# Self-attention of a decoder layer rebuilt around row and column groups of the TensorE array

**Trace summary.** The page is one execution under the profiler, slowest core; times in us unless marked ns, Lnnn a source line. Parts: engine busy times, 40 slices in busy tenths (PEclk is TensorE's granted clock), DMA queues, the critical chain, the costliest instruction groups (busy, mean ns, idle before and its releaser), DMA issues. The chain is left out here.

```text
span 1011.7 us, 15673 instructions
## 1 busy us (share of the span) xinstructions
PE 983.9 (97%) x5096; PEld 806.0 (80%) x5096; DVE 592.7 (59%) x973; ACT 429.5 (42%) x1239; POOL 381.9 (38%) x375
## 2 busy tenths in 40 slices
PE   5999999989999999999999999999999989999998
PEld 3777777877888888888888888888888768888787
DVE  3766666636776676666766657667666873343100
ACT  2777777751532533533533433533432543333100
POOL 6422222253652642642642633634523422222200
PEclk8999999989999999999999999999999999999999
DMA  6000000211120210210210210200200112222001
GB/s 202 13 11 11 11 10 10 63 52 52 41 61 5 63 43 0 73 31 0 73 31 0 73 31 0 81 23 13 80 0 1 33 32 70 65 71 67 11 32 42
DMA packets 49954, 39.98 MB, mean 40 GB/s; under 512 B 4128, under 2 KB 40096, under 8 KB 49920
## 3 DMA queue, kind: packets, MB, share of 16 engines
q1 hardware_dynamic: 49536, 38.48, 12.9%
q0 software_dynamic: 384, 1.05, 0.4%
HBM read 37.43 MB, written 2.10 MB: 39 GB/s over the span
## 5 line engine op out<-in xcount | busy, mean ns | idle before, releaser
L617 PE MATMUL bank<-cross_wo_hl,cross_outT_hl 128*128 128x512 f32 x768 | 191.7, 398 | 1.0 <-POOL cross_wo_hl L611 0.6
L617 PE MATMUL bank<-hsT_hl,cross_wqkv_hl 128*128 128x512 f32 x768 | 188.2, 394 | 0.0
L617 PEld LDWEIGHTS bank<-cross_wo_hl,cross_outT_hl 128*128 128x128 f32 x768 | 143.1, 188 | 35.5 <-POOL cross_wo_hl L611 1.6
L617 PEld LDWEIGHTS bank<-hsT_hl,cross_wqkv_hl 128*128 128x128 f32 x768 | 141.9, 188 | 29.3
L932 ACT ACTIVATE cross_scores<-cross_scores,cross_negmax 128x128 f32<-128x128 f32 x256 | 99.8, 391 | 127.2 <-DVE cross_negmax L870 127.2
L792 POOL TENSOR_TENSOR cross_qT<-rotated,rotated_other_half 128x512 f32<-128x512 f32 x64 | 82.8, 1293 | 161.9 <-DVE rotated_other_half L834 161.9
L617 PE MATMUL bank<-hsT_hl,ff_gate_upT_hl 128*128 128x512 f32 (+1 forms) x528 | 120.4, 390 | 2.7 <-DVE ff_gate_upT_hl L1134 2.7
L617 PEld LDWEIGHTS bank<-hsT_hl,ff_gate_upT_hl 128*128 128x128 f32 (+1 forms) x528 | 97.7, 185 | 25.0 <-DVE ff_gate_upT_hl L1134 3.1
L942 ACT CAST cross_outT_hl<-bank 128x512 fp32r<-128x512 f32 x64 | 37.1, 580 | 143.4 <-PE bank L617 142.5
L832 DVE TENSOR_TENSOR rotated<-bank,cosT 128x512 f32<-128x512 f32 x80 | 55.2, 691 | 71.3 <-PE bank L617 71.1
L617 PE MATMUL bank<-ctxT_hl,cross_wqkv_hl 128*128 128x512 f32 x384 | 94.3, 394 | 1.1 <-PEq L74 1.1
(11 more groups left out here) (115 smaller groups left out, 1534.9 us busy)
## 6 DMA issues: line engine op xcount, KB each, us to landing
staged_rows<-in_wq SPq DMA_DIRECT2D x32, 256.0 KB, 2.9
staged_rows<-in_wo SPq DMA_DIRECT2D x32, 256.0 KB, 2.7
staged_rows<-in_wg SPq DMA_DIRECT2D x10, 256.0 KB, 2.9
staged_rows<-in_wu SPq DMA_DIRECT2D x10, 256.0 KB, 2.9
staged_rows<-in_wd SPq DMA_DIRECT2D x10, 256.0 KB, 2.8
ctx_tok<-in_ctx SPq DMA_DIRECT2D x8, 256.0 KB, 2.6
staged_rows<-in_wk SPq DMA_DIRECT2D x8, 256.0 KB, 3.1
staged_rows<-in_wv SPq DMA_DIRECT2D x8, 256.0 KB, 3.1
```

The source lines that it names most:

```text
L617: i = nc.tensor.matmul(out, stationary[:, a], moving[:, b], start=(first and k == 0), stop=(last and k == 2))
```

**Old kernel.**

| | us |
|---|---|
| median of 3 runs | 1014.11 |
| lowest, highest | 1013.4, 1018.02 |
| the profiled execution | 1013.56, span 1011.7 |

**Task.**

```python
def _L0_attn_ref(hidden_states, Wq, Wkv, Wo):      # 32 heads of 16, one shared key and value head
    b, s, h = hidden_states.shape                  # 8, 128, 512
    q = (hidden_states @ Wq).reshape(b, s, 32, 16)
    kv = hidden_states @ Wkv                       # Wkv is 512 x 32
    k, v = (kv[..., :16], kv[..., 16:])
    scores = jnp.einsum('bqhd,bkd->bhqk', q, k) * 16 ** -0.5
    bias = slopes[:, None, None] * (pos[None, None, :] - pos[None, :, None])   # alibi
    scores = jnp.where(causal[None, None], scores + bias[None], -jnp.inf)
    attn = jax.nn.softmax(scores, axis=-1)
    out = jnp.einsum('bhqk,bkd->bqhd', attn, v).reshape(b, s, h)
    return out @ Wo

x = x + _L0_attn_ref(_layernorm(x), L0_attn_Wq, L0_attn_Wkv, L0_attn_Wo)
x = x + _L0_xattn_ref(_layernorm(x), ctx_4096, ctx_4096, ...)   # 32 heads of 128, 8 key and value heads
x = x + _L0_ffn_ref(_layernorm(x), W_gate, W_up, W_down)        # 512 -> 1376 -> 512, silu
```

**Change tried.** Only self-attention is rewritten.

- Queries are made transposed, from split (high and low fp32r) weights and split normalised rows, 256 columns at a time for two sequences; the query transposes are gone. Keys are made the same way for two sequences. The output product uses split fp32r operands, three products instead of one fp32 product.
- Scores of eight heads (an octet) are four fp32 matmuls with 32 rows of depth and 256 columns, each in its own row group of the array and its own PSUM bank.
- The values and ones (32 columns) are the weights, and the transposed probabilities of four heads (512 columns) stream past them, fp32, four such matmuls in four column groups of one PSUM bank. The result is copied out by ScalarE and transposed back by TensorE before it is normalised.
- Transposed probabilities have one PSUM bank instead of two; the scores have four, and four slots in SBUF.
- The alibi biases are made by ScalarE. The low halves of the weights and of the context are made by GpSimd.
- The rotary tables have a buffer of their own, are fetched from step 19 and transposed within the last two sequences. TensorE does 24 transposes of the identity at the start.
- Loops are unrolled.

```diff
+OCTETS = HEADS // 8
+SLOTS1 = 4
+WARM = 24
...
-    SC, TB, OB, G = ps[0:2], ps[2:4], ps[4:6], ps[6:8]
-    x, hsT, ctxT = m["x"], m["hsT_hl"], m["ctxT_hl"]
+    SC, TB, ON, G0, G1 = ps[0:4], ps[4], ps[5], ps[6], ps[7]
+    x, hsT, ctxT, w = m["x"], m["hsT_hl"], m["ctxT_hl"], m["wqkv_hl"]
...
+        wo = sb("self_wo_hl", [P, 2, KT, DM], F32R)
...
+        qT = sb("self_qT", [P, 2, KT, 2 * P])
+        kT = sb("self_kT_8_times", [P, 2 * P])
+        kexp = sb("self_k_by_head", [P, 2, 2, P])
+        v = sb("self_v_and_ones", [P, 2, 2 * HD1])
+        S = sb("self_scores", [P, SLOTS1, QUAD, P])
+        negmax = sb("self_negmax", [P, SLOTS1, QUAD])
+        PT = sb("self_probsT", [P, HALF, QUAD * P])
+        oT = sb("self_outT", [P, QUAD * P])
...
+            def keys_by_head(s):
+                pool.wait_ge(sem["kT"], s // 2 + 1)
+                if s >= 2:
+                    pool.wait_ge(sem["scores1"], OCTETS * (s - 1))
+                nc.gpsimd.tensor_tensor(kexp[:, s % 2], kT[:, (s % 2) * P:(s % 2 + 1) * P].unsqueeze(1).to_broadcast([P, 2, P]),
+                                        head_of_row.unsqueeze(2).to_broadcast([P, 2, P]), ALU.mult).then_inc(sem["kexp"], 1)
+            def w_low(t, dst, src):
+                pool.wait_ge(sem["w1_high"], t + 3)
+                nc.gpsimd.tensor_tensor(dst[1], src, dst[0].bitcast(F32), ALU.subtract).then_inc(sem["w1_low"], 1)
...
-            for h in range(HEADS):
-                nc.gpsimd.tensor_scalar(bias[:, h, :], rel[:], slopes[h], None, ALU.mult).then_inc(sem["bias"], 1)
...
+                if 2 <= u < 2 + KT:
+                    wo_low(u - 2)
...
+            def bias_scores(n):
+                i = n % 2
+                dve.wait_ge(sem["scores1"], n // 2 + 1)
+                if n >= SLOTS1:
+                    dve.wait_ge(sem["probs_transposed1"], n - SLOTS1 + 1)
+                dve.wait_ge(sem["bias"], QUAD * (min(n, STEPS - 1) + 1))
+                nc.vector.tensor_tensor(S[:, n % SLOTS1].rearrange("p (i a) k -> p i (a k)", i=2), m["psum"][:, 2 * i:2 * i + 2, 0:2 * P],
+                                        bias[:, QUAD * (n % STEPS):QUAD * (n % STEPS) + QUAD, :].rearrange("p (i a) k -> p i (a k)", i=2),
+                                        ALU.add).then_inc(sem["biased1"], 1)
+            def max_of(n):
+                dve.wait_ge(sem["biased1"], n + 1)
+                nc.vector.tensor_reduce(negmax[:, n % SLOTS1, :], S[:, n % SLOTS1], AX.X, ALU.max, negate=True).then_inc(sem["max1"], 1)
...
+            def make_bias(first, last):
+                if first == 0:
+                    act.wait_ge(sem["consts_loaded"], 16)
+                for h in range(first, last):
+                    nc.scalar.mul(bias[:, h, :], rel, slopes[h]).then_inc(sem["bias"], 1)
...
+            def copy_probsT(n):
+                act.wait_ge(sem["probs_transposed1"], n + 1)
+                if n >= HALF:
+                    act.wait_ge(sem["pv1"], n // HALF)
+                nc.scalar.copy(PT[:, n % HALF], TB[:]).then_inc(sem["probsT1"], 1)
+            def exp_of(n):
+                act.wait_ge(sem["max1"], n + 1)
+                for j in range(QUAD):
+                    e = nc.scalar.activation(S[:, n % SLOTS1, j, :], S[:, n % SLOTS1, j, :], ACT.Exp, bias=negmax[:, n % SLOTS1, j:j + 1])
+                e.then_inc(sem["exp1"], 1)
+            def copy_outT(k):
+                act.wait_ge(sem["pv1"], k + 1)
+                if k >= 1:
+                    act.wait_ge(sem["outT_turned1"], k)
+                nc.scalar.copy(oT[:], ON[:]).then_inc(sem["outT1"], 1)
...
+            make_bias(0, QUAD)
+            act.wait_ge(sem["wkv1_loaded"], 16)
+            nc.scalar.copy(w[:, 4, 0].rearrange("p t (r d) -> p t r d", r=8), wkv[:, :, 0:HD1].unsqueeze(2).to_broadcast([P, KT, 8, HD1])).then_inc(sem["w1_high"], 1)
+            nc.scalar.copy(wv[:, :, 0:HD1], wkv[:, :, HD1:2 * HD1]).then_inc(sem["w1_high"], 1)
+            wq_high(0)
+            xnT_high(0, G0)
+            xnT_high(1, G1)
+            wq_high(1)
+            make_bias(QUAD, 2 * QUAD)
+            copy_k(0, TB)
+            copy_q(0, ON)
+            wq_high(2)
+            wq_high(3)
+            make_bias(2 * QUAD, 3 * QUAD)
+            for u in range(OCTETS * SEQS):
+                b, o = u // OCTETS, u % OCTETS
+                more = b + 2 - b % 2 < SEQS
+                c = b // 2 + 1
+                if u >= 1:
+                    copy_probsT(2 * u - 2)
+                if u >= 3 and u % 2 == 1:
+                    copy_outT((u - 3) // 2)
+                if o == 0 and b >= 3:
+                    hs_high(b - 3)
+                if o == 3 and b >= 1:
+                    attnT_high(b - 1)
+                exp_of(2 * u)
+                if u == 0:
+                    copy_q(1, G0)
+                    make_bias(3 * QUAD, 4 * QUAD)
+                if o == 1 and b % 2 == 0 and more:
+                    xnT_high(b + 2, G1)
+                    xnT_high(b + 3, G0)
...
+                if u in (25, 26, 29, 30):
+                    copy_tables({25: 0, 26: 1, 29: 2, 30: 3}[u])
+                if u >= 1:
+                    copy_probsT(2 * u - 1)
+                exp_of(2 * u + 1)
+                if u == 0:
+                    copy_q(2, G1)
+                    copy_q(3, G0)
+                if u <= 1:
+                    make_bias(4 * QUAD + 2 * QUAD * u, 6 * QUAD + 2 * QUAD * u)
+                if 1 <= u < 1 + KT:
+                    wo_high(u - 1)
+                if o == 0:
+                    ctx_high(b)
+                if u - 24 in range(PIECES):
+                    piece_high(nc, act, m, sem, (u - 24) % SLOTS, (u - 24) // SLOTS + 1, w[:, u - 24])
...
+            def q_product(i, bank):
+                c, j = i // KT, i % KT
+                pe.wait_ge(sem["w1_low"], j + 1)
+                pe.wait_ge(sem["xnT_low"], 2 * c + 2)
+                for t in range(KT):
+                    e = products(nc, bank[:, 0:2 * P], w[:, j, :, t], hsT[:, :, t, 2 * c * P:2 * (c + 1) * P], t == 0, t == KT - 1)
+                e.then_inc(sem["q1"], 1)
+            def k_product(c, bank):
+                pe.wait_ge(sem["wkv1_low"], 1)
+                pe.wait_ge(sem["xnT_low"], 2 * c + 2)
+                for t in range(KT):
+                    e = products(nc, bank[:, 0:2 * P], w[:, 4, :, t], hsT[:, :, t, 2 * c * P:2 * (c + 1) * P], t == 0, t == KT - 1)
+                e.then_inc(sem["k1"], 1)
+            def v_product(b):
+                pe.wait_ge(sem["wkv1_low"], 2)
+                pe.wait_ge(sem["xnT_low"], b + 1)
+                for t in range(KT):
+                    nc.tensor.matmul(G0[:, 0:2 * HD1], block_of(hsT[:, 0, t], b), wv[:, t, 0:2 * HD1], start=(t == 0), stop=False)
+                    e = nc.tensor.matmul(G0[:, HD1:2 * HD1], block_of(hsT[:, 1, t], b), wv[:, t, 0:HD1], start=False, stop=(t == KT - 1))
+                e.then_inc(sem["v1"], 1)
+            def scores(u):
+                b, o = u // OCTETS, u % OCTETS
+                pe.wait_ge(sem["qT"], KT * (b // 2) + o + 1)
+                pe.wait_ge(sem["kexp"], b + 1)
+                if u >= 1:
+                    pe.wait_ge(sem["biased1"], 2 * u)
+                for i in range(HALF):
+                    e = nc.tensor.matmul(SC[i][:, 0:2 * P], qT[32 * i:32 * i + 32, b // 2 % 2, o, (b % 2) * P:(b % 2 + 1) * P],
+                                         kexp[32 * i:32 * i + 32, b % 2].rearrange("p a k -> p (a k)"), start=True, stop=True)
+                e.then_inc(sem["scores1"], 1)
+            def turn_probs(n):
+                pe.wait_ge(sem["exp1"], n + 1)
+                if n >= 1:
+                    pe.wait_ge(sem["probsT1"], n)
+                for j in range(QUAD):
+                    i = nc.tensor.transpose(TB[:, j * P:(j + 1) * P], S[:, n % SLOTS1, j, :], ident[:])
+                i.then_inc(sem["probs_transposed1"], 1)
+            def weighted_sums(k):
+                pe.wait_ge(sem["probsT1"], HALF * (k + 1))
+                pe.wait_ge(sem["v"], k // 2 + 1)
+                if k >= 1:
+                    pe.wait_ge(sem["attn"], k)
+                for c in range(HALF):
+                    e = nc.tensor.matmul(ON[32 * c:32 * c + 32, :], v[:, k // 2 % 2, :], PT[:, c, :], start=True, stop=True)
+                e.then_inc(sem["pv1"], 1)
+            def turn_outT(k):
+                pe.wait_ge(sem["outT1"], k + 1)
+                transpose4(ON, oT, "outT_turned1")
...
+            def out_product(b, tiles):
+                pe.wait_ge(sem["attnT_low"], b + 1)
+                pe.wait_ge(sem["w1_low"], 2 * KT)
                 for t in tiles:
+                    for k, (i, j) in enumerate(((0, 0), (0, 1), (1, 0))):
+                        e = nc.tensor.matmul(G0[:], attnT(i, b)[:, t], wo[:, j, t], start=(t == 0 and k == 0), stop=(t == KT - 1 and k == 2))
...
+            for i in range(WARM):
+                nc.tensor.transpose(SC[i % 2][:, 0:P], ident[:], ident[:])
```

(217 more changed lines are left out.)

518 lines of the change are left out of this document (169 added, 349 removed).

**Effect.** Run time went down by 4.2%.

| kernel | median us (lowest to highest) | ratio to before, 95% interval |
|---|---|---|
| before | 1014.11 (1013.4 to 1018.02) | |
| changed | 973.16 (971.74 to 973.7) | 0.9583 (0.9542 to 0.9624) |

The change saves 41 us. The forecast was 977 us with a range of 962 to 995.

A forecast was written before the change was run, and what follows sets the result against it. The prediction took ScalarE, tied to TensorE by the single transpose bank, as the new limit at 21.2 us a sequence. Its terms, 29 - 3 + 11 = 37 us saved, gave 977 us, range 962 to 995.

The forecast's parts named there:

- The strongest counter-case: Self-attention: row and column groups run one after another, TensorE needs 27 us a sequence, kernel about 1024 us; slower overall 0.06.
- the sum for the rest of TensorE: Self-attention on TensorE: projections and everything besides scores, probability transposes, value products and turning back, 8.4 us a sequence.
- Overlap of the groups: Self-attention scores: four fp32 products of 256 columns per octet take 0.6 us if row groups overlap, 2.4 a sequence.
- TensorE no longer the limit: Self-attention: TensorE's work sums to 17.4 us a sequence, so another engine becomes the limit.
- ScalarE sets the pace: Self-attention: exponentials 10.2, eight copies 4.7, other copies near 4, sum 19 us; with one transpose bank 21.2 a sequence.
- the 29 of the sum: First to last exponentials: eight sequences at 21.2 us instead of 24.8 save about 29 us.
- The start: Before and around the first exponentials: they come at 17 instead of 21.61, but ScalarE's biases cost about 8: loss of 3.
- The tail: Last exponentials to first cross-attention product: 5 us instead of 15.8, with table transposes earlier; a gain of 11.

**Why the prediction was right, and where its steps missed.**

- **The outcome.** The forecast was 37 us saved, 977 us. It was 41 us, 973.16. The main cause is that the four score matmuls of eight heads, each on 32 rows of the array, and the four value matmuls, each on 32 columns, run at the same time. With both made to follow one another the kernel took 1049.06 us, 76 more, and was 3.6% slower than before. With the score matmuls alone made to follow one another it took 1010.45 us, 37 more. Not all of this is overlap: both kernels also had a lower granted clock. From sequences at full clock alone the overlap is worth an estimated 70 us for both sets (8.8 a sequence) and 32 us for the scores (4.0 a sequence). In the trace four score matmuls take 0.64 us together against 1.92 one after another, and four value matmuls 0.99 us against 3.43. The new form without any overlap is a loss: scores of eight heads take 1.92 us where the old form took 1.08, value products of sixteen heads 3.43 plus about 0.6 for turning the output back, where it took 3.2. (In that run the value weights were also 128 columns wide instead of 32, whose part was not measured.)
- **The strongest counter-case was real.** The prediction named row and column groups that run one after another as the way to be slower, with 27 us a sequence and 1024 us. Without overlap a sequence takes 28.4 to 29.8 us and the kernel 1049 us. The price was too low mostly because the sum for the rest of TensorE was 1.4 us a sequence short (below), and because it counted on a shorter tail, which did not come.
- **Overlap of the groups.** The prediction counted on 0.6 us for the scores of eight heads, and it was 0.64. The factor is 1.92 / 0.64 = 3.0 for rows and 3.43 / 0.99 = 3.5 for columns. The Trainium skill, "TensorE: Matmul & The Clock Gate", in its section on packing small matmuls, measured 3.07 for four row tiles with 512 columns; this case's trace comes near, with 3.0 at 256 columns of fp32.
- **TensorE no longer the limit: missed.** I summed 17.4 us of TensorE a sequence. The trace gives about 18.8: transposes of probabilities 3.7, scores 2.6, value products 2.0, turning back 1.2, and 9.3 for projections and other transposes, where I had 8.4. The projections were the most mis-sized term. TensorE is busy 96% of two windows of about two sequences each, and 19.15 of the 19.34 us of the fourth sequence.
- **ScalarE sets the pace: missed in the main.** I summed 19 us of ScalarE and, with the single bank, 21.2 us a sequence. Its busy time was 16.7 to 17.5 us in the third to sixth sequences, and sequences took 19.3 us and 20.0 to 20.5 in turn. With one exponential for four, about 4.4 us a sequence less for ScalarE, the third to sixth sequences together took 76.3 us instead of 79.2, and TensorE then had no gap (18.76 us busy in a sequence of 18.76); the kernel took 963.3 us. With one output product of three, less than 2 us a sequence off TensorE, the same sequences took 75.3 us and the kernel 967.98. With both they took 70.9 us and the kernel 949.32. So TensorE is the nearer limit: a microsecond taken from it gave more than one taken from ScalarE. ScalarE is close behind and takes part of the gain, and with both relieved the sequences gained 8.3 us where the two alone gave 2.9 and 4.0. The whole kernels gained 24 us against 10 and 5, which looks like more interplay, but part of that is the granted clock (0.993 to 1.000 in the run with both, 0.986 to 0.991 in the one with the shorter output product). What the single bank of transposed probabilities costs is my reading of the waits: from 60 to 165 us TensorE stood 6.1 us for ScalarE's copies out of it, about 1.2 a sequence, where before, with two banks, its transposes waited 0.4 us in all. A kernel with the new form and two such banks was not run. The stretch between first and last exponentials fell by 37.0 us instead of the 29 of the sum.
- **The start.** I put the first exponentials at 17 us, and they came at 17.88 instead of 21.61. I charged 8 us for the biases that ScalarE now makes. The first eight quads (a quad is four heads, eight are one sequence) took 23.0 us, as long as before (22.7), against 19.1 to 20.5 for later ones, so no more than about 3 us of the biases shows. The sum had a loss of 3 us here, and the first exponentials alone were a gain of nearly 4. Why they came earlier was not tested.
- **The tail: missed.** I forecast 5 us instead of 15.8 between the last exponentials and cross-attention, because the table transposes had gone from it. They had (3.6 us of TensorE at half clock), and still the tail took 16.7 us. It is a chain of small steps, most of them waiting for another engine: transposes, copy, value products (1.06 us), copy, turning back, normalisation, transposes, split, and then the last output product of 5.46 us, at about half clock. Half clock is nothing new there: the tail before had a granted clock of 0.50 to 0.64 from 217 to 229 us. The turning back and the split of the operand are new links. Spreading the output product of the seventh sequence over the gaps left the chain as long (10.0 us to the last output product against 10.2) and the kernel at 973.54 us.
- **Luck in the total.** The tail was 12 us too large in the sum (11 forecast, -0.9 measured) and the other two terms together 15 us too small (-3 and 29 forecast, 3.7 and 37.0 measured). The total was near because the errors cancelled.

**What to carry to other kernels.**

Small matmuls gain much from row and column groups, but only through the overlap: make a variant in which they share one group, and the trace tells what the overlap is worth before anything else is tuned. When a change frees the limiting engine, add up both engines' work anew: here TensorE stayed the nearer limit with 18.8 us a sequence, and ScalarE stood at 17. Compare variants over stretches in which both have the same granted clock: over four such sequences two cuts gave 2.9 and 4.0 us alone and 8.3 together, while the whole kernels showed 10, 5 and 24. Cost a tail as a chain of steps with their hand-overs, and not as what was taken out of it.

**What the hardware showed.**

- Four fp32 matmuls with 32 rows and 256 columns took 0.64 us in four row groups and 1.92 us in one; four with 32 columns of weights and 512 moving columns took 0.99 us in four column groups, and 3.43 us with 128 columns of weights each.
- A low stretch of TensorE's granted clock, 0.62 over 184 to 188 us, came after an interval in which TensorE was busy 2.01 of 4 us, and made the last output product 5.46 us, where at full clock (2.4 GHz) the same matmuls took 3.02.
- The granted clock differs between kernels over instructions that are the same. Up to the first exponentials it was 1.00 in the kernel with both cuts, 0.90 in the changed one and 0.82 in the one with the spread output product, and they came at 16.56, 17.88 and 18.79 us. The last two are the same up to 176 us; over 30 to 40 us one had 1.00 and the other 0.69, and the first sequence took 23.0 us and 25.6. So a gain of 2 us in a stretch with gaps can't be read from one profile.
